# A two-layer transformer kernel on one core: block 0 prepared in pairs, keys loaded during the expert loop, first slab inside retention, statistics first

## The chip, the cores and the metric

The kernel runs on one core of one Trainium2 chip. The metric is the device time of one execution in microseconds (us); before and after are compared by medians of runs on the same chip.

## The reference, cut to what matters

Input x has 32 sequences of 64 tokens and 256 channels (2048 tokens); ctx has the same shape. Two layers, each a residual around an attention and a residual around a mixture of 16 experts with inner width 176:

```python
x = x + retention(layernorm(x), ctx, ctx)      # 2 heads of 128, scores summed over the batch,
                                               # group norm of O, relu gate, projection wo
x = x + moe6(layernorm(x))                     # top 6 of 16, softmax weights
x = x + attention(layernorm(x), ctx, ctx)      # 16 heads of 16, causal
x = x + moe4(layernorm(x)) + shared(...)       # top 4 in 2 of 4 groups, weights normalised
# an expert: silu(h @ w_gate.T) * (h @ w_up.T) @ w_down.T, times its combine weight
```

## The kernel before

The 2048 tokens are 16 tiles of 128 rows (NT = 16) in four blocks of four (TPB = 4). Five instruction streams (SyncE `sp` for loads, GpSimd `pool`, ScalarE `act`, VectorE `dve`, TensorE `pe`) are written out by hand, each in its own order, and wait for each other's semaphores. The stages are:

1. First norm, keys and queries of retention, one summed score matrix (to about 39 us).
2. Retention's loop, 16 tiles and a few turns to drain, to about 124 us. In turn i TensorE makes O of tile i-1 (L1374), value and gate of tile i (`values_and_gate`), turns wy of tile i-3 and projects tile i-4 (L1391). VectorE makes the product wy of tile i-1 (L991, L992), then the group norm's statistics of tile i (L996, L998), adds the projection to x (L1002) and takes x's statistics (`tile_stats`). GpSimd multiplies the gate by gamma and beta (L533, L534) and turns variance into a scale (L536 to L538); ScalarE applies it (L674). `norm_scale` on GpSimd turns four tiles' statistics into the next norm's scale. From turn 7 on the tiles of block 0 are normalised, turned one by one (`transposes(1, t)`), split into a rounded part and a rest (`high` on ScalarE, `low` on VectorE) and multiplied by the split router (`logits`). Blocks 1 to 3 go in pairs (`transpose_pair`, `copy_pair`, `native_logits`) with one plain product.
3. The slab loop, to 235 us: block 0 goes through all 16 experts densely, 22 slabs of 128 inner rows (STEPS = 22). Each step has a gate half and an up half (L1242 to L1244, three products of split operands each, `half`), ScalarE's silu (L711), VectorE's products (`sgc`, L1072, and h, L1077), the split of the next slab's weights (`split_up`, L1059) and the down product of the slab before (`down`). Slabs 0 and 1 are split on GpSimd (`first_up`, L544). Beside it blocks 1 to 3 are routed (`router_shift`, `places_of`, `row_places`) and GpSimd scatters their rows to a region per expert, 72 indirect DMAs (`send_rows`, L558). SyncE writes padding rows (`send_pads`, L407).
4. The first expert loop, 87 tiles of gathered rows, to 464 us (`expert_tiles(0)`): `load_rows` (L417, L418), turn (L1482), up product (L1491), silu, product, turn (L1500), down product (L1510), scaled copy to one of four buffers ys (L748), and a scatter that adds into a table in DRAM (L576). Tile i goes to table i%3 (SUMS = 3) and waits for scatter i-3. Before the loop stand `add_sum(0)` (L1054), block 0's statistics, `norm_scale(2, 0)`, two normalised tiles and the first queries. Keys of attention's tile 0 are loaded in the loop.
5. Attention, 16 tiles, to about 628 us. In turn i TensorE makes scores of tile i (L1544, L1547) from `keys_at(i)`, 1 MB loaded by `load_keys` (L438), values times probabilities of tile i-2 (L1576) and turns the probabilities of tile i-1 (L1589). VectorE masks (L1150) and reduces (L1154), normalises (L1159, L1161) and, by the table TAKEN, sums the tables of tiles 4 to 15 (`take_sums`, L1129, L1130) from a ring of loads (`load_sums`); GpSimd shifts (L598) and adds the result to x (L587). Values come in four loads (`load_values`, L442); tiles 4 and later need the last of them.
6. Shared experts as 12 slab steps, beside the routing of layer 1; then the second expert loop, 79 tiles with two tables (scatters at L616), and the last sums.

The order of the work is fixed by these queues. SyncE's part between the first expert loop and attention is:

```python
sp.wait_ge(ey_done, TILES[0])
load_keys(1)
load_values(0)
load_keys(2)
all_scattered(FIRST[1])
for t in range(TPB, 2 * TPB):
    load_sums(t)
```

## Time and profile before

| | |
|---|---|
| median of 3 runs | 925.31 us (925.09 to 928.49) |
| profiled execution | 927.17 us, span of its instructions 925.3 us |
| TensorE busy | 795.1 us (86%), mean granted clock 0.928 |
| VectorE, ScalarE, GpSimd busy | 481.5, 315.1, 516.1 us |
| DMA moved | 147.25 MB, mean 159 GB/s |

The span runs from the first to the last instruction of one execution; busy times are sums of instructions on one engine, and several engines are busy at once. The granted clock is the share of TensorE's full speed (2.4 GHz) that the chip let it have. A line such as L996 is a line of the kernel before.

### The profile page before, as it was taken

The page shows a single profiled execution, that of the slowest core. Times are in us where ns is not written, and L with a number is a line of the kernel's source. Part 1 is how long each engine was busy: PE and PEld are TensorE (multiplying, and loading weights), DVE is VectorE, ACT ScalarE, POOL GpSimd, SP SyncE. Part 2 cuts the span into 40 slices and gives each one's busy share as a digit, 9 for nine tenths or more (in the row PEclk, how much of TensorE's full clock was granted, in tenths as well). Part 3 has the DMA queues.
Part 4 walks back from the last instruction along what each step waited for, and adds up shares of the span by engine and source line. Part 5 has one row for each costly group of instructions (what it writes and reads, how often), then busy time and mean ns, then how long its engine had stood idle before and what let it go on. Part 6 is the DMA issues. An engine that isn't in the chain of part 4 may idle for free.

```text
span 925.3 us, 17234 instructions
## 1 busy us (share of the span) xinstructions
PE 795.1 (86%) x4397; PEld 588.1 (64%) x4417; DVE 481.5 (52%) x1333; ACT 315.1 (34%) x681; POOL 516.1 (56%) x495
## 2 busy tenths in 40 slices
PE   6877788999699999999966777769798999999980
PEld 3565667788477777777723445558675777777760
DVE  5365655776344444444446977635633444444434
ACT  4134354544133333333333435235221333333330
POOL 2166547777066666666633734567762666666660
PEclk9988889999799999999997979959999999999995
DMA  9900038797366776667589633219743666766658
GB/s 321 329 29 23 24 136 285 268 329 279 116 108 106 106 111 106 106 109 109 81 239 379 237 121 134 85 65 390 287 166 74 106 109 105 113 105 105 108 74 284
DMA packets 120715, 147.25 MB, mean 159 GB/s; under 512 B 34992, under 2 KB 105136, under 8 KB 118064
## 3 DMA queue, kind: packets, MB, share of 16 engines
q1 hardware_dynamic: 90192, 104.33, 36.1%
q0 software_dynamic: 30432, 41.83, 25.6%
q8 instruction: 42, 0.69, 0.3%
q14 instruction: 49, 0.40, 0.1%
HBM read 95.61 MB, written 58.49 MB: 167 GB/s over the span
## 4 chain that ended last, share of the span: by engine, by line
PE 50%; POOL 7%; DVE 7%; DMA 4%; issue 4%; SPq 2%; ACT 0%; POOLq 0%; DVEq 0%
PE psum L1491 22%; PE psum L1510 15%; POOL region L558 6%; PE psum L1482 4%; PE psum L1500 4%; PE psum L1547 2%; PE psum L1576 1%; DMA sums<-w_raw,meta 1%; DVE work L1150 1%; DVE x L1129 1%; DMA arena<-in_keys 1%; DMA arena<-last 1%; DMA last<-w_raw,meta 1%; DVE stats L832 1%; DVE smax L1154 1%
## 5 line engine op out<-in xcount | busy, mean ns | idle before, releaser
L1491 PE MATMUL psum<-arena,w_raw 128*128 x664 | 227.6, 466 | 1.6 <-DVE w_raw L1112 1.0
L576 POOL DMA_INDIRECT sums<-w_raw,meta x87 | 135.3, 1556 | 91.5 <-ACT w_raw L748 75.3
L616 POOL DMA_INDIRECT last<-w_raw,meta x79 | 123.0, 1557 | 90.7 <-DMA last<-w_raw,meta 34.1
L1510 PE MATMUL psum<-arena,w_raw 88*128 x664 | 170.6, 379 | 0.0
L558 POOL DMA_INDIRECT region<-arena,place_idx x136 | 138.3, 1017 | 40.9 <-issue 40.9
L1117 DVE COPY w_raw<-psum 88x256 f32<-88x256 f32 x166 | 69.8, 421 | 163.4 <-PE psum L1500 161.4
L1491 PEld LDWEIGHTS psum<-arena,w_raw 128*128 128x128 f32 x664 | 114.6, 193 | 38.7 <-issue 4.2
L748 ACT ACTIVATE w_raw<-psum,meta 128x256 f32<-128x256 f32 x166 | 78.7, 474 | 126.6 <-PE psum L1510 125.8
L1510 PEld LDWEIGHTS psum<-arena,w_raw 88*128 88x128 f32 x664 | 112.8, 190 | 9.2
L742 ACT ACTIVATE work<-psum 128x176 f32<-128x176 f32 x166 | 52.7, 318 | 170.0 <-PE psum L1491 170.0
L1112 DVE COPY w_raw<-psum 128x256 f32<-128x256 f32 x166 | 70.4, 424 | 73.5 <-PE psum L1482 73.5
L1500 PEld LDWEIGHTS psum<-ident,work 128*88 128x88 f32 x332 | 40.2, 122 | 46.6 <-issue 28.8
L598 POOL TENSOR_TENSOR work<-work,smax 128x1024 f32<-128x1024 f32 x16 | 30.4, 1902 | 69.2 <-DVE smax L1154 69.2
L1482 PE MATMUL psum<-ident,w_raw 128*128 128x128 f32 x332 | 64.5, 276 | 3.9 <-DMA meta<-region 3.5
L1500 PE MATMUL psum<-ident,work 128*88 128x128 f32 x332 | 63.4, 273 | 0.0
L1482 PEld LDWEIGHTS psum<-ident,w_raw 128*128 128x128 f32 x332 | 47.3, 144 | 21.9 <-issue 2.9
L1121 DVE TENSOR_TENSOR work<-work,psum 128x176 f32<-128x176 f32 x166 | 53.7, 324 | 6.7 <-ACT work L742 6.7
L1547 PE MATMUL psum<-arena,q_t 128*64 128x512 f32 x128 | 40.7, 719 | 18.4 <-DMA arena<-in_keys 11.5
L1242 PE MATMUL psum<-x_hi,w_hi 128*128 128x512 f32 x112 | 46.4, 415 | 3.0 <-DVE w_lo L1059 3.0
L1243 PE MATMUL psum<-x_lo,w_hi 128*128 128x512 f32 x112 | 44.8, 400 | 0.0
L1244 PE MATMUL psum<-x_hi,w_lo 128*128 128x512 f32 x112 | 44.7, 399 | 0.0
L1150 DVE SCALAR_TENSOR_TENSOR work<-psum,floor 128x1024 f32<-128x1024 f32 x16 | 19.5, 1219 | 28.3 <-PE psum L1547 28.1
(252 smaller groups left out, 1275.6 us busy)
## 6 DMA issues: line engine op xcount, KB each, us to landing
w_raw<-region SPq DMA_DIRECT2D x166, 128.0 KB
arena<-in_wexp SPq DMA_DIRECT2D x32, 608.0 KB
arena<-in_keys SPq DMA_DIRECT2D x16, 1024.0 KB, 4.9
w_raw<-in_w SPq DMA_DIRECT2D x25, 384.0 KB, 5.0
region<-xn SPq DMA_DIRECT2D x34, 144.0 KB, 1.8
last<-in_pad SPq DMA_DIRECT2D x2, 2176.0 KB, 19.8
arena<-in_vals SPq DMA_DIRECT2D x4, 1088.0 KB, 7.9
arena<-last SPq DMA_DIRECT2D x8, 512.0 KB, 6.6
```

Source lines behind the costliest of these rows:

```text
L558: pool.indirect_dma_start(region_d[layer], bass.IndirectOffsetOnAxis(ap=place_idx[:, t, k:k + 1], axis=0), row_buf[:, t, :], None).then_in ...
L576: pool.indirect_dma_start(sums_d[i % SUMS], bass.IndirectOffsetOnAxis(ap=meta[:, i % META, 0:1].bitcast(U32), axis=0), ys[:, i % YS, :], N ...
L616: pool.indirect_dma_start(last_d[i % 2], bass.IndirectOffsetOnAxis(ap=meta[:, i % META, 0:1].bitcast(U32), axis=0), ys[:, i % YS, :], None ...
L748: act.activation(ys[:, j % YS], bank[6 + j % 2][:, 0:D], ACT.Copy, scale=meta[:, j % META, 1:2]).then_inc(ey_evac, 1)
L1112: dve.tensor_copy(xTe[:, (i + 1) % 2], bank[(i + 1) % 2][:, 0:D]).then_inc(xt_evac, 1)
L1117: dve.tensor_copy(hTe[0:HALF_HID, j % 2], bank[4 + j % 2][0:HALF_HID, 0:D]).then_inc(eht_evac, 1)
L1121: dve.tensor_tensor(he[:, i % 2], sge[:, i % 2], bank[2 + i % 2][:, HID:2 * HID], ALU.mult).then_inc(eh_ready, 1)
L1482: last = pe.transpose(bank[t % 2][:, P * k:P * (k + 1)], xg[:, t % XG, P * k:P * (k + 1)], ident[:])
L1491: last = pe.matmul(bank[2 + i % 2][:, 0:2 * HID], xTe[:, i % 2, P * k:P * (k + 1)], experts[:, bass.ds(at[i] + 2 * HID * k, 2 * HID)], sta ...
L1500: last = pe.transpose(bank[4 + j % 2][0:HALF_HID, P * k:P * (k + 1)], he[:, j % 2, HALF_HID * k:HALF_HID * (k + 1)], ident[:])
L1510: last = pe.matmul(bank[6 + j % 2][:, 0:D], hTe[0:HALF_HID, j % 2, P * k:P * (k + 1)], experts[0:HALF_HID, bass.ds(at[j] + (2 * DK * HID + ...
L1547: last = pe.matmul(out[q], q_t[:, p, g, q], keys[:, g, b], start=False, stop=True, skip_group_check=True)
```

## The change

- VectorE takes the group norm's statistics of tile i ahead of the product of tile i-1.
- Block 0 is turned in two pairs and gets plain router logits; its two parts come from `high_pair` and `low_pair` out of the copied pair.
- Slab 0's gate and up halves stand in turns 17 and 18 of retention; `first_up(0)` moves to GpSimd's turn 12. In the slab loop `split_up` stands ahead of the product with the weights, `native_logits(2)` and `(3)` one step later, between gate and up, and block 1's places in step 1.
- `add_sum(0)`, block 0's statistics, `norm_scale(2, 0)`, the first normalised tiles and queries stand inside the first expert loop.
- The first expert loop adds into two tables. The keys of tiles 0, 1 and 2 are loaded during it, the latter two into the space of the slab weights and of x's parts; SyncE therefore waits for the last down product before it loads rows.
- After the loop SyncE first waits for the last scatters and loads sums, then values and keys 3 and 4; values 1 to 3 stand one key load later. In attention x's statistics stand ahead of the sums, and the shared slabs are split two or three turns later.

The diff, cut to its core (`x_split`, `keys_in` and `sums_in` are semaphores; some declarations and a moved copy of `first_up` and `half` are left out):

```diff
-SUMS = 3
-RING = 5
+SUMS = 2
+RING = 10
...
+        keys_1 = nc.alloc_sbuf_tensor_at("keys_1", [P, key_width], F32, offset=keys_1_at)
+        keys_2 = nc.alloc_sbuf_tensor_at("keys_2", [P, key_width], F32, offset=x_hi_at)
...
-            return ln == 1 and j > 0 or ln == 3 and j == NBLK - 1
+            return ln == 1 or ln == 3 and j == NBLK - 1
...
-                return bank[0][:, 0:D]
+                return bank[TILES[0] % 2 if t == 0 else 0][:, 0:D]
...
-            return bank[5] if t // TPB == 1 else bank[4]
+            return bank[5] if t // TPB < 2 else bank[4]
...
-            at = late if t == 0 else key_width * ((t - 1) % 2)
-            return arena[:, at:at + key_width]
+            if t < 3:
+                return (arena[:, late:late + key_width], keys_1[:], keys_2[:])[t]
+            return arena[:, key_width * (t % 2):key_width * (t % 2 + 1)]
...
+            def load_keys(t):
+                if t > 4:
+                    sp.wait_ge(s_done, t - 1)
+                sp.dma_start(keys_at(t), keys_d[t]).then_inc(keys_in[key_slot(t)], 16)
...
+            sp.wait_ge(down_done, STEPS)
...
-                if i == XG:
-                    sp.dma_start(keys_at(0), keys_d[0]).then_inc(first_keys_in, 16)
-            def load_keys(t):
-                at_least(sp, s_done, t - 1)
-                sp.dma_start(keys_at(t), keys_d[t]).then_inc(keys_in[t % 2], 16)
+                if i in (XG, 2 * XG, 3 * XG):
+                    load_keys(i // XG - 1)
...
             sp.wait_ge(ey_done, TILES[0])
-            load_keys(1)
-            load_values(0)
-            load_keys(2)
...
-            for m in range(SHARED_SLABS):
-                sp.dma_start(w_raw[:, m, :], w1_d[m]).then_inc(slab_in, 16)
-            for t in range(3, NT):
+            load_values(0)
+            load_keys(3)
+            load_keys(4)
+            for t in range(8, 11):
+                load_sums(t)
+            for t in range(5, NT):
                 load_keys(t)
-                if 3 < t < 3 + NBLK:
-                    load_values(t - 3)
-                if t + 5 < NT:
-                    load_sums(t + 5)
+                if t == 5:
+                    for m in range(SHARED_SLABS):
+                        sp.dma_start(w_raw[:, m, :], w1_d[m]).then_inc(slab_in, 16)
+                if t - 4 < NBLK:
+                    load_values(t - 4)
+                if t + 6 < NT:
+                    load_sums(t + 6)
...
+                if t == 12:
+                    first_up(0)
...
-            first_up(0)
...
-            norm_scale(2, 0)
...
+                if i == FIRST[0] + 6:
+                    norm_scale(2, 0)
...
-                if t in (5, 6):
-                    split_slab(t - 5)
+                if t in (8, 9):
+                    split_slab(t - 8)
...
+            def high_pair(t):
+                act.wait_ge(tr_evac[1], t + 2)
+                cols = slice(P * t, P * (t + 2))
+                act.copy(x_hi[:, 0, :, cols].rearrange("p k (u n) -> p k u n", u=2),
+                         xT_routed[:, t:t + 2].rearrange("p u (k n) -> p k u n", k=DK)).then_inc(tr_hi, 2)
+            NORMALISED = {7: (0,), 8: (1,), 9: (2, 3), 10: (4,), 11: (5,), 12: (6, 7)}
...
-                if PREP_FROM < i <= PREP_FROM + TPB:
-                    high(1, i - PREP_FROM - 1)
-                if PREP_FROM <= i < PREP_FROM + 2 * TPB:
-                    normalise(1, i - PREP_FROM)
+                if i in (10, 11):
+                    copy_pair(2 * (i - 10))
+                for t in NORMALISED.get(i, ()):
+                    normalise(1, t)
+                if i in (11, 12):
+                    high_pair(2 * (i - 11))
...
                         act.activation(sge[:, i % 2], bank[2 + i % 2][:, 0:HID], ACT.Silu).then_inc(esilu_ready, 1)
+                    if layer == 0 and i in (first + 10, first + 11):
+                        normalise(2, i - first - 10)
+                    if layer == 0 and i == last:
+                        queries(0)
...
-            for t in range(2):
-                normalise(2, t)
-            queries(0)
...
-                if i in (4, 5):
-                    slab_high(i - 4)
+                if i in (6, 7):
+                    slab_high(i - 6)
...
+            def low_pair(t):
+                dve.wait_ge(tr_hi, t + 2)
+                cols = slice(P * t, P * (t + 2))
+                dve.tensor_tensor(x_lo[:, 0, :, cols].rearrange("p k (u n) -> p k u n", u=2),
+                                  xT_routed[:, t:t + 2].rearrange("p u (k n) -> p k u n", k=DK),
+                                  x_hi[:, 0, :, cols].bitcast(F32).rearrange("p k (u n) -> p k u n", u=2),
+                                  ALU.subtract).then_inc(x_split, 1)
...
             for i in range(NT + 3):
+                if i < NT:
...
+                    dve.wait_ge(o_done, i + 1)
+                    chain(dve.bn_stats(gn_stats[:, p, :], bank[p][:, 0:D]))
...
+                    dve.bn_aggr(gn_mv[:, p, :], gn_stats[:, p, :]).then_inc(gn_var, 1)
...
-                if PREP_FROM < i <= PREP_FROM + TPB:
-                    low(1, i - PREP_FROM - 1)
+                if i in (12, 13):
+                    low_pair(2 * (i - 12))
...
+                if 2 <= m + 1 < STEPS:
+                    split_up(m + 1)
...
-                if 2 <= m + 1 < STEPS:
-                    split_up(m + 1)
...
-            add_sum(0)
-            dve.wait_ge(y_added, 1)
-            for t in range(TPB):
-                tile_stats(2, t)
...
+                    if layer == 0 and i == first - 1:
+                        add_sum(0)
+                        dve.wait_ge(y_added, 1)
+                    if layer == 0 and first < i <= first + TPB:
+                        tile_stats(2, i - first - 1)
...
-                chain(dve.tensor_tensor(x[:, t, :], x[:, t, :], sums[:, u, 0], ALU.add))
-                chain(dve.tensor_tensor(x[:, t, :], x[:, t, :], sums[:, u, 1], ALU.add))
...
+                for n in range(1, SUMS):
+                    chain(dve.tensor_tensor(x[:, t, :], x[:, t, :], sums[:, u, n - 1], ALU.add))
...
-                for t in TAKEN.get(i, ()):
-                    take_sums(t)
...
+                for t in TAKEN.get(i, ()):
+                    take_sums(t)
...
+            def half(m, out, base):
+                for k in range(DK):
+                    w = slice(base + P * k, base + P * (k + 1))
+                    last = three(out, (w_hi[:, m % 2, w], w_lo[:, m % 2, w]), (x_hi[:, 0, k], x_lo[:, 0, k]),
+                                 k == 0, k == DK - 1)
+                return last
+            def first_gate():
+                pe.wait_ge(x_split, 2)
+                pe.wait_ge(first_up_split, 1)
+                half(0, bank[0], 0).then_inc(gate_done, 1)
+            def first_half_up():
+                half(0, bank[2], DK * P).then_inc(up_done, 1)
...
-                if PREP_FROM + 1 < i <= PREP_FROM + 1 + TPB:
-                    logits(1, i - PREP_FROM - 2)
-                if PREP_FROM < i <= PREP_FROM + TPB:
-                    transposes(1, i - PREP_FROM - 1)
+                if i in (9, 10):
+                    transpose_pair(2 * (i - 9))
+                if i == 12:
+                    native_logits(0)
...
+                    first_gate()
+                if i == 18:
+                    first_half_up()
...
                 at_least(pe, silu_ready, m - 1)
-                half(bank[q], 0).then_inc(gate_done, 1)
-                if m == 0:
-                    pe.wait_ge(weights_ready, 1)
+                if m > 0:
+                    half(m, bank[q], 0).then_inc(gate_done, 1)
+                if m == 1:
                     places_of(1, 1)
-                if m == 1:
                     transpose_pair(2 * TPB + 2)
+                if m in (2, 6):
+                    native_logits(2 + m // 6)
...
-                half(bank[2 + q], DK * P).then_inc(up_done, 1)
+                if m > 0:
+                    half(m, bank[2 + q], DK * P).then_inc(up_done, 1)
                 if m == 0:
+                    pe.wait_ge(weights_ready, 1)
                     transpose_pair(2 * TPB)
-                if m == 1:
-                    native_logits(2)
...
-                if m == 5:
-                    native_logits(3)
...
+                    elif layer == 0 and i + 1 == end:
+                        pe.wait_ge(xt_evac, end - 1)
+                        transposes(2, 0)
...
-            transposes(2, 0)
-            pe.wait_ge(tr_evac[2], 1)
...
-                    if i == 0:
-                        pe.wait_ge(first_keys_in, 16)
-                    else:
-                        pe.wait_ge(keys_in[i % 2], 16 * (i // 2 + i % 2))
+                    pe.wait_ge(keys_in[key_slot(i)], keys_loaded(i))
...
```

## Rows read from the trace of the kernel before

**Rows 1.** The chain that ended last, by line, from the page.
```profile
PE psum L1491 22%; PE psum L1510 15%; POOL region L558 6%; PE psum L1482 4%; PE psum L1500 4%; PE psum L1547 2%; PE psum L1576 1%; DMA sums<-w_raw,meta 1%; DVE work L1150 1%; DVE x L1129 1%; DMA arena<-in_keys 1%; DMA arena<-last 1%; DMA last<-w_raw,meta 1%; DVE stats L832 1%; DVE smax L1154 1%
```

**Rows 2.** Timeline of one turn of retention: start us, us, engine, line.
```profile
74.68 0.42 DVE L996 BATCH_NORM_STATS2 gn_stats<-psum 128x6 f32<-128x256 f32 x1
...
76.68 0.56 ACT L674 ACTIVATE work<-psum,gn_below,gn_rstd 128x256 f32<-128x256 f32 x1 [1.33 <-POOL gn_below L538]
...
78.68 0.42 DVE L996 BATCH_NORM_STATS2 gn_stats<-psum 128x6 f32<-128x256 f32 x1
```

**Rows 3.** Windows in retention: us, busy time (instructions), granted clock, DMA.
```profile
66.20:83.30 17.10, 11.71 (x70) 9.12 (x69) 11.50 (x31) 8.48 (x22) 11.35 (x24) 0.98 0.00 1
83.30:102.80 19.50, 16.50 (x73) 13.45 (x73) 8.51 (x27) 7.26 (x20) 9.33 (x19) 0.75 0.08 27
110.50:123.70 13.20, 9.55 (x40) 6.90 (x39) 7.17 (x26) 4.28 (x10) 3.89 (x7) 0.61 0.00 0
```

**Rows 4.** The statistics of retention, all sixteen: ns, first and last start.
```profile
L996 DVE BATCH_NORM_STATS2 gn_stats<-psum x16: 419/423/432, 42.2 to 110.5; 128x6 f32<-128x256 f32 x16
```

**Rows 5.** Timeline from retention's last residual to the last row scatter.
```profile
123.24 0.42 DVE L1002 TENSOR_TENSOR x<-x,psum 128x256 f32<-128x256 f32 x1 [0.26 <-PE psum L1391]
...
126.22 1.29 POOL L544 TENSOR_TENSOR w_lo<-w_raw,w_hi 128x512 fp32r<-128x512 f32 x1
...
127.96 0.48 PE L1242 MATMUL psum<-x_hi,w_hi 128*128 128x512 f32 x1
...
132.12 1.47 POOL L558 DMA_INDIRECT region<-arena,place_idx  x1 [0.19 <-issue]
...
227.54 1.40 POOL L558 DMA_INDIRECT region<-arena,place_idx  x1 [0.31 <-issue]
```

**Rows 6.** Windows in the slab loop.
```profile
150.05:165.20 15.15, 12.76 (x79) 11.15 (x78) 7.93 (x30) 4.16 (x10) 11.70 (x12) 0.89 0.81 286
...
176.00:235.50 59.50, 58.38 (x354) 49.74 (x352) 43.59 (x103) 26.02 (x52) 41.33 (x39) 1.00 0.83 296
```

**Rows 7.** Waits between 124 and 240 us: total, times, longest.
```profile
PE psum L1242 <- DVE w_lo L1059: 3.0, 2, 1.5
...
PE psum L1277 <- DVE place_idx L945: 2.4, 1, 2.4
```

**Rows 8.** Timeline: first row load and fourth tile of both expert loops.
```profile
237.94 0.37 SPq L417 DMA_DIRECT2D w_raw<-region  x1
...
250.40 0.38 PE L1482 MATMUL psum<-ident,w_raw 128*128 128x128 f32 x2
...
694.59 0.36 SPq L417 DMA_DIRECT2D w_raw<-region  x1
...
704.97 0.38 PE L1482 MATMUL psum<-ident,w_raw 128*128 128x128 f32 x2
```

**Rows 9.** The chain's pieces at the attention's start: start us, us.
```profile
466.50 10.05 DMA sums<-w_raw,meta
...
484.84 8.35 DMA arena<-in_keys
...
506.43 1.22 DVE work L1150
```

**Rows 10.** VectorE's groups from 506 to 547 us.
```profile
L1129 DVE TENSOR_TENSOR x<-x,arena 128x256 f32<-128x256 f32 x5 | 8.5, 1703 | 0.0
...
L1130 DVE TENSOR_TENSOR x<-x,arena 128x256 f32<-128x256 f32 x5 | 4.2, 838 | 0.2
```

**Rows 11.** DMA issues, last number: median us from issue to landing.
```profile
arena<-in_vals SPq DMA_DIRECT2D x4, 1088.0 KB, 7.9
...
region<-arena,place_idx POOLq DMA_INDIRECT x136, 2.4
...
sums<-w_raw,meta POOLq DMA_INDIRECT x87, 4.1
last<-w_raw,meta POOLq DMA_INDIRECT x79, 3.9
```

61 lines of the change are left out of this document (30 added, 31 removed).

## The prediction

> **What bounds the kernel now.** I read the chain that ended last first [rows 1]: the reader is to see that TensorE's two expert products (L1491, L1510) hold 37% of the span, and that the rest is in small pieces: row scatters of GpSimd, adds of VectorE, landings of DMA. The change touches no product of the expert loops, where TensorE is busy without a gap, so anything gained or lost lies in four places between and before them. For these I read windows, then the timeline across each border.
>
> In retention no engine is full. From 66.2 to 83.3 us, four turns by the starts of L996, TensorE, VectorE and GpSimd are each busy for 11.4 to 11.7 us of 17.1, 2.9 us a turn where a turn takes 4.3 [rows 3]. One turn on the timeline says why: statistics at 74.68, GpSimd's scale, yn at 76.68, two products on VectorE, and only then the next statistics at 78.68 [rows 2]. It is a ring of 4.0 us through three engines, because VectorE's order puts the statistics of tile i behind the product of tile i-1. Turns 9 to 12 prepare block 0 with its split logits and take 6.5 us each [rows 3]. Sixteen statistics span 42.2 to 110.5, 4.55 us a turn [rows 4]. The slab loop runs at 4.25 us a step over its last 14 steps with TensorE full; steps 5 and 6 take 15.2 us instead of 8.5 [rows 6].
>
> **The change, part by part.**
>
> A, retention. Statistics first cuts the ring: tile i's statistics then need only bank i%2 free, so the chain passes two tiles at a time, 4.0 plus about 0.8 for the products of attention (L1374) for two turns, 2.4 a turn. The fullest engine is then the bound, 2.9 [rows 3]; with waits between engines I take 3.3. Fifteen turns make 49.5. Not hidden: the wait of GpSimd for norm_scale(1, j) at turns 7, 11 and 15, about 1.9 us each (from L1002's start at 123.24 to L544's at 126.22 less 1.1 for the add and its statistics, [rows 5]), and first_up(0), 1.29, now at turn 12: of these 7.0 I count 4.7, as its queue has some 0.3 us of slack a turn. VectorE's routing work and low_pair in turns 12 to 15: 3.5. With 0.5 for the start that is 58.2 against 68.3, so 10 less. Pairs replace four turns' waits for the split; they are inside that figure.
>
> The tail gives part back. L1391 of the last two tiles, and so x_added, now comes behind 12 products of slab 0 (six for the gate, six for up). A full step of 4.25 [rows 6] has 12 such products and 12 half as wide, so these take 2.8 at full clock and 5.6 at half; the tail ran at 0.61 of the clock, the third window of [rows 3]. TensorE idles before it and is denser after, so I take 3.3. Step 1's gate cannot profit: it waits for first_up(1), which stands on GpSimd behind norm_scale(1, 3), behind the last x: 123.24 to 127.96, 4.7 us, whatever slab 0 has done [rows 5]. And statistics moved forward lie about 1 us further from the product that follows. So the tail costs 4, retention nets 6 less. Bounds: 0 (every gain spent in the tail) and 14 (2.9 a turn and a full clock in the tail).
>
> B, slab loop. split_up before sgc takes away two waits of 1.5 for L1059, and native_logits moved behind the next gate takes away the 2.4 for place_idx and the slow clock behind it [rows 7]: steps 5 and 6 become 8.5 plus 2.9 of transposes, places and logits, 11.4 for 15.2. Together 6.8. But row loads also wait for GpSimd's 72 scatters, which start 4.2 behind step 1's gate and do not shorten: the last issued at 227.54 and landed 2.4 later, 102.0 behind that gate [rows 5, 11]. The slab route is now 110.0 (127.96 to 237.94, [rows 5, 8]) less 6.8, 103.2, so the loop still decides, with 1.2 to spare. The new down_done wait on SP is covered by the pads, for the load stands 2.5 behind the last product already. I take 6.5; bounds 3 and 8.
>
> C, into the expert loop. Statistics, norm and first queries leave the border and are spread in the loop. Layer 1's loop begins without them: from its first row load to its fourth tile 10.4 us, against 12.5 in layer 0 [rows 8]. 2 less. In the loop the added statistics (0.6), normalise (0.6) and one transposition pair fit in gaps of VectorE and ScalarE.
>
> D, two tables in place of three. Scatter i now waits for i-2. Turns of 2.49 us give 4.98 for a landing of 4.1; layer 1 already does this, at 3.9 [rows 11]. Three key loads of 1 MB share the engines and may hold up row loads and scatters; the four ys buffers give about 5 us. I count 1 more (0 to 3).
>
> The Trainium skill (DMA: Bandwidth & Descriptors, Queues, rings and completion order) has an engine alternate between queue rows packet by packet, so a key load on SP's row would not hold GpSimd's scatters back. The trace differs in one place: the last scatter, beside two key loads and the values, holds the chain for 10.05 us [rows 9]. By the page D would be 0, and the sum one less.
>
> E, start of attention. Before, keys 1 and 2 and values went out ahead of the wait for the last scatter, and sums could be issued only at 476.6 (466.50 and 10.05, [rows 9]). Now that scatter lands alone: 466.5, 0.4 for the one two before it, 4.1 [rows 11], so 471.0. Eight sum loads at about half a us of issue each, then values at 475.0 (landing at 480, the 5 us lying between one load alone and the median of 7.9, [rows 11]) and keys 3 at 483, where it landed at 493.2 [rows 9]. Forward from there: values by tile 0 at 480 to 482, its normalising 483, sums of tiles 6 and 7 485.5, norm_scale 487.5, normalise and transposition of tile 4 489, values by tile 1 491, probabilities turned 492, scores of tile 4 to 494.7. L1150 of tile 4 starts at 495 instead of 506.4 [rows 9]: 11.5 less, bounds 5 and 13.
>
> F, attention's turns 4 to 9. One of two adds goes. L1129 takes 1.70 and L1130 0.84 [rows 10]; statistics slip in ahead, while GpSimd shifts. Between 0.8 and 1.2 a turn, I take 1.0 for six turns. Against it: values(3) is now behind key 7, which waits for scores 5, and turn 6 needs it about 6.3 later, while a load by the median takes 7.9 plus 0.8 of issue: 2 back. Net 4 less, bounds 0 and 8.
>
> In the same place a rule can be weighed. L1129, two inputs in SBUF, takes 1.70 us while GpSimd works; the residual's add from PSUM takes 0.42 [rows 5, 10]. The Trainium skill (SBUF — State Buffer, Who interferes with whom) says such an instruction stands still until the GpSimd instruction that reads SBUF ends. The trace agrees. By it the add that stays keeps its wait, 1.2 a turn at most; without the rule it would be 2.1 and F nearer 8. It speaks against A too: denser turns put VectorE's wy products against GpSimd's gates more often.
>
> **The sum.** -6 -6.5 -2 +1 -11.5 -4 = -29. The profiled execution took 927.17 (span 925.3 and 1.9 around it): 898.2. The median of the runs is 925.31, 1.9 lower, so 896.
>
> **The rivals.**
> 1. Retention gives nothing. The denser turns wait for each other, by the lock just told, and slab 0 delays x_added by its full 5.6. For: clock 0.61 in that stretch and step 1's gate chained to the last x [rows 3, 5]. Against: VectorE is busy for only 2.9 us a turn. Time: 896 + 6 = 902, and 905 if it costs 3.
> 2. Attention's start stays bound by transfers: values, keys 3 and 4 and sums queue one behind the other, so that E is 5 and F 0: 896 + 10.5 = 906. For: 8.35 for keys 3 [rows 9]. Against: 2 MB of keys and a third of the sums have left the queue.
> 3. Everything goes at the fullest engine's rate: A 12, F 8, E 12.5: 896 - 6 - 4 - 1 = 885.
> 4. Slower: scatters of the first loop become the bound. Each waits for the one two before, so a landing of L us costs 87 x (L/2 - 2.49). At 4.1 it costs nothing; at 5.65 it eats the 29; at 6.0 it costs 44 and gives 940. For: 10.05 in the chain [rows 9]. Against: medians of 4.1 and 3.9 [rows 11], and that keys share only a dozen turns.
> 5. Gains that only shift waits, within 0.5%: the slab loop's gain is held by scatters, retention's by the tail and attention's by key loads.
>
> **How the numbers follow.** Forecast 0.60 (its own range 888 to 904), rival 1 0.14, rival 2 0.12, rival 3 0.08, rival 4 0.03, rival 5 0.03. The range 883 to 909 holds the forecast and most of rivals 1 to 3; the bounds of the parts taken all at one side would be 867 and 921, which is too unlikely. A measurement here tells 0.5% (4.6 us) from no change. Faster by more than that: 0.94; within 0.03; slower 0.03.
>
> **What would show it.** A: L996's 16 starts span about 58 us, and L1242's first two starts lie before the last L1002; the gap from that L1002 to the second slab's gate stays 4.7. B: no wait of L1242 for L1059 beyond 0.5, and 103 us from step 1's gate to the first row load. C: 10.4 from that load to the fourth tile. D: the first expert loop keeps 2.49 a tile, and scatters that wait for DMA without TensorE waiting. E: last scatter lands about 4 us after its start, first sum load near it, no wait of scores for keys over 2 us. F: one add a turn, turns of 5.8. I would be wrong if the retention turn stays near 4, if slab 0 stretches the tail, or if the first expert loop takes over 2.49 a tile.

## The result and the profile after

The changed kernel takes 913.06 us (median of 4 runs, 912.45 to 913.41) beside 926.90 us of the kernel before (4 runs, 925.09 to 930.25): a ratio of 0.9865, 95% interval 0.9832 to 0.9899. That is 13.8 us less where 29 were forecast, and outside the range of 883 to 909. The profiled execution took 913.41 us with a span of 911.6, at a mean granted clock of 0.93; before it was 925.3 at 0.928.

The page's chain by line shows what came forward. GpSimd's row scatters (L577, before L558) now hold 9%:

```profile
PE psum L1548 20%; PE psum L1567 15%; POOL region L577 9%; PE psum L1557 4%; PE psum L1536 4%; PE psum L1628 3%; PE psum L1599 2%; DMA arena<-in_vals 2%; PE psum L1286 1%; PE psum L1287 1%; PE psum L1288 1%; PE psum L1280 1%; PE psum L1450 1%; DMA x<-in_x 1%; DMA arena<-last 1%
```

Retention, the sixteen statistics (L1032, before L996), by the answer for that line, and then two windows (columns as in [rows 3]):

```profile
L1032 DVE BATCH_NORM_STATS2 gn_stats<-psum x16: 399/432/433, 42.0 to 103.5; 128x6 f32<-128x256 f32 x16
```
```profile
53.16:65.73 12.57, 11.35 (x64) 8.44 (x63) 10.29 (x29) 6.04 (x17) 11.22 (x23) 1.00 0.01 3
65.73:84.12 18.39, 11.56 (x58) 9.36 (x57) 8.07 (x21) 8.24 (x21) 11.56 (x23) 0.84 0.09 29
```

The last statistics start 7.0 us earlier than in [rows 4]. In the first window four turns take 12.57 us, 3.1 each, and TensorE and GpSimd work for 2.8 of them: that is the ring gone. In the second, three turns take 18.39 us with nearly the same work of TensorE, 11.56. The timeline inside it:

```profile
75.05 0.43 DVE L1032 BATCH_NORM_STATS2 gn_stats<-psum 128x6 f32<-128x256 f32 x1 [1.95 <-PE psum L1433]
...
78.89 0.42 DVE L1046 TENSOR_TENSOR x<-x,psum 128x256 f32<-128x256 f32 x1 [2.38 <-PE psum L1450]
...
81.95 0.60 ACT L665 ACTIVATE arena<-x,offset,rstd 128x256 f32<-128x256 f32 x1 [8.16 <-POOL offset L530]
82.45 0.35 ACT L697 COPY work<-psum 128x256 f32<-128x256 f32 x1
...
82.86 1.22 PE L1433 MATMUL psum<-work,arena 128*128 128x128 f32 x4 [4.01 <-ACT work L697]
...
84.12 0.43 DVE L1032 BATCH_NORM_STATS2 gn_stats<-psum 128x6 f32<-128x256 f32 x1 [4.13 <-PE psum L1433]
```

ScalarE stands at L665, tile 4's normalising, for 8.16 us; its copy for the next turn (L697) is queued behind, and TensorE and VectorE wait for that.

From retention's last add to the first row load, on the timeline (answers to [rows 5, 8]):

```profile
119.18 0.42 DVE L1046 TENSOR_TENSOR x<-x,psum 128x256 f32<-128x256 f32 x1 [0.65 <-PE psum L1450]
...
122.16 1.27 POOL L547 TENSOR_TENSOR w_lo<-w_raw,w_hi 128x512 fp32r<-128x512 f32 x1
...
123.48 0.79 PE L1286 MATMUL psum<-x_hi,w_hi 128*128 128x512 f32 x1 [2.19 <-POOL w_lo L547]
...
128.48 1.41 POOL L577 DMA_INDIRECT region<-arena,place_idx  x1 [0.34 <-DVE place_idx L989]
...
227.30 0.96 POOL L577 DMA_INDIRECT region<-arena,place_idx  x1 [0.30 <-issue]
...
231.45 0.37 SPq L429 DMA_DIRECT2D w_raw<-region  x1
...
242.41 0.38 PE L1536 MATMUL psum<-ident,w_raw 128*128 128x128 f32 x2
```

Step 1's gate (L1286) comes 4.5 us earlier than L1242 in [rows 5], waits 2.19 us for slab 1's low half, and its first product takes 0.79 us: half clock (from 123.48 to 127.50 the granted clock is 0.50). The last scatter is issued at 227.30 where it was 227.54 before, and lands 2.74 us later, at 230.04. The last slab product ended at 235.72 before, well behind that landing; now it ends at 227.97, ahead of it, so the scatter holds the first row load. The window of step 1, and the rest of the slab loop:

```profile
123.48:131.58 8.10, 8.10 (x35) 6.33 (x36) 5.39 (x15) 4.67 (x10) 4.32 (x5) 0.63 0.65 218
131.58:227.97 96.39, 93.70 (x574) 80.49 (x572) 69.98 (x175) 47.63 (x89) 75.36 (x70) 1.00 0.82 290
```

The chain's pieces at attention's start (answer to [rows 9]) and the DMA issues (answer to [rows 11]):

```profile
463.59 3.69 DMA sums<-w_raw,meta
...
471.12 7.39 DMA arena<-in_vals
478.55 3.24 PE psum L1628 x32
...
487.60 1.78 PE psum L1628 x32
...
499.09 10.64 DMA arena<-in_vals
509.77 3.23 PE psum L1628 x32
```
```profile
arena<-in_vals SPq DMA_DIRECT2D x4, 1088.0 KB, 9.5
...
sums<-w_raw,meta POOLq DMA_INDIRECT x87, 3.9
```

The last scatter of the first loop lands after 3.69 us where it took 10.05. But values 0 take 7.39, and values 3, issued at 499.09, 10.64.

**The prediction's terms against the two profiled executions**, each from the starts of the same instruction:

| term | forecast | measured | from |
|---|---|---|---|
| A retention, to step 1's gate | -6 | -4.5 | 127.96 to 123.48 |
| B slab loop, to the first row load, beyond A | -6.5 | -2.0 | 237.94 to 231.45 |
| C row load to fourth tile | -2 | -1.5 | 12.46 to 10.96 |
| D fourth tile to scores 0 on VectorE | +1 | +3.2 | 217.0 to 220.2 |
| E scores 0 to scores 4 | -11.5 | -8.6 | 39.0 to 30.4 |
| F scores 4 to the last scores | -4 | -0.5 | 88.0 to 87.5 |
| sum | -29 | -13.9 | span -13.7 |

### The profile page after: what moved, and what is told of

It reads as the page before. It is cut to its first block, busy times and chain, and to the rows that moved or that the text cites. A ratio compares the mean times of both kernels' runs of the same rounds, so it can differ in the third digit from the quotient of the medians.

```text
span 911.6 us, 17228 instructions
## 1 busy us (share of the span) xinstructions
PE 796.5 (87%) x4417; PEld 589.2 (65%) x4417; DVE 469.3 (51%) x1318; ACT 316.0 (35%) x681; POOL 522.2 (57%) x495
## 4 chain that ended last, share of the span: by engine, by line
PE 62%; POOL 13%; DVE 8%; DMA 6%; issue 6%; SPq 4%; ACT 1%; POOLq 0%; DVEq 0%; ACTq 0%
PE psum L1548 20%; PE psum L1567 15%; POOL region L577 9%; PE psum L1557 4%; PE psum L1536 4%; PE psum L1628 3%; PE psum L1599 2%; DMA arena<-in_vals 2%; PE psum L1286 1%; PE psum L1287 1%; PE psum L1288 1%; PE psum L1280 1%; PE psum L1450 1%; DMA x<-in_x 1%; DMA arena<-last 1%
## 5 line engine op out<-in xcount | busy, mean ns | idle before, releaser
L1548 PE MATMUL psum<-arena,w_raw 128*128 x664 | 227.0, 465 | 3.6 <-DVE w_raw L1151 2.0
L577 POOL DMA_INDIRECT region<-arena,place_idx x136 | 141.3, 1039 | 41.1 <-issue 40.7
L1567 PEld LDWEIGHTS psum<-arena,w_raw 88*128 88x128 f32 x664 | 112.8, 190 | 9.2
L617 POOL TENSOR_TENSOR work<-work,smax 128x1024 f32<-128x1024 f32 x16 | 30.4, 1903 | 50.4 <-DVE smax L1198 50.3
L1286 PE MATMUL psum<-x_hi,w_hi 128*128 128x512 f32 x112 | 47.7, 426 | 2.2 <-POOL w_lo L547 2.2
L1287 PE MATMUL psum<-x_lo,w_hi 128*128 128x512 f32 x112 | 46.2, 413 | 0.0
L1628 PE MATMUL psum<-arena,work 128*64 128x34 f32 x512 | 35.0, 244 | 12.8 <-DMA arena<-in_vals 11.3
L1628 PEld LDWEIGHTS psum<-arena,work 128*64 128x64 f32 x512 | 33.2, 159 | 15.6 <-DMA arena<-in_vals 11.8
```

The lines of the kernel that those rows point to most:

```text
L577: pool.indirect_dma_start(region_d[layer], bass.IndirectOffsetOnAxis(ap=place_idx[:, t, k:k + 1], axis=0), row_buf[:, t, :], None).then_in ...
L1286: pe.matmul(out, a[0], b[0], start=start, stop=False)
L1548: last = pe.matmul(bank[2 + i % 2][:, 0:2 * HID], xTe[:, i % 2, P * k:P * (k + 1)], experts[:, bass.ds(at[i] + 2 * HID * k, 2 * HID)], sta ...
L1567: last = pe.matmul(bank[6 + j % 2][:, 0:D], hTe[0:HALF_HID, j % 2, P * k:P * (k + 1)], experts[0:HALF_HID, bass.ds(at[j] + (2 * DK * HID + ...
L1628: last = pe.matmul(bank[1][S * b:S * (b + 1), VW * n:VW * (n + 1)], probsT[:, p, q], vals[:, 2 * j + b, n, :], start=True, stop=True)
```

## The experiments

Each edit is made to the changed kernel unless said otherwise. Ratios are to the kernel before, run beside it on the same chip; the changed kernel has 0.9865 and, run again, 0.9861. A ratio's 95% interval reaches 0.003 to 0.004 to either side, so a difference of 0.004 to 0.005 between two kernels is at the limit of what can be told apart, and less is not told apart. So stretches of the traces come first. They are gathered here (us from the span's start; "loop" is from the third Silu of the first expert loop to the last, 208.9 before; "tail" is from that last Silu to the first load of sums; the last three columns are attention's scores 0 to 4, 4 to 9 and 9 to 15, by VectorE's row maxima, L1198). The tail and the stretch from scores 0 overlap: scores 0 start 7.7 or 7.8 us behind the last Silu whatever the tail, in all kernels but g1_keys (12.3) and i1_values_first (11.2):

| kernel | last statistics | last add | last slab product ends | first row load | loop | tail | 0-4 | 4-9 | 9-15 | ratio |
|---|---|---|---|---|---|---|---|---|---|---|
| before | 110.5 | 123.2 | 235.7 | 237.9 | 208.9 | 15.8 | 39.0 | 40.7 | 47.3 | 1 |
| changed | 103.5 | 119.2 | 228.0 | 231.5 | 212.1 | 11.3 | 30.4 | 42.0 | 45.5 | 0.9865 |
| changed again | 102.5 | 117.8 | 225.9 | 229.6 | 211.4 | 11.3 | 30.4 | 42.2 | 45.0 | 0.9861 |
| e1_norm4 | 97.9 | 113.7 | 222.5 | 225.6 | 211.8 | 11.8 | 30.8 | 42.0 | 45.5 | 0.982 |
| e2_values | 103.8 | 119.5 | 228.3 | 231.4 | 210.7 | 10.3 | 30.8 | 34.9 | 46.2 | 0.9778 |
| e3_slab0 | 103.7 | 117.0 | 223.1 | 227.6 | 215.2 | 10.1 | 29.7 | 41.8 | 46.1 | 0.9802 |
| e4_stats | 111.6 | 126.5 | 235.5 | 239.1 | 211.2 | 10.1 | 28.3 | 41.7 | 45.4 | 0.9968 |
| g1_keys | 104.2 | 120.0 | 228.8 | 231.8 | 213.1 | 15.1 | 28.4 | 42.1 | 45.5 | 0.9906 |
| g2_up1 | 102.1 | 117.8 | 222.9 | 227.3 | 212.2 | 11.5 | 29.4 | 41.3 | 46.1 | 0.9812 |
| g3_values0 | 101.4 | 117.0 | 225.7 | 229.4 | 211.3 | 15.7 | 34.5 | 38.8 | 45.4 | 0.983 |
| h1_tables3 | 102.6 | 118.4 | 227.2 | 229.7 | 213.2 | 9.4 | 32.9 | 43.7 | 48.5 | 0.986 |
| h2_parts | 100.5 | 117.2 | 225.0 | 228.0 | 213.2 | 10.1 | 29.3 | 41.7 | 45.4 | 0.9843 |
| f4_three | 99.2 | 115.7 | 220.8 | 224.4 | 212.1 | 10.1 | 30.8 | 33.1 | 45.4 | 0.964 |
| f3_four | 99.6 | 112.8 | 218.5 | 222.0 | 210.9 | 12.2 | 30.6 | 34.3 | 46.0 | 0.9631 |
| i1_values_first | 101.2 | 116.9 | 225.6 | 229.3 | 211.0 | 14.8 | 28.1 | 42.1 | 45.4 | 0.9794 |
| i2_keys34 | 102.6 | 118.2 | 227.0 | 230.6 | 212.2 | 10.2 | 34.5 | 42.3 | 46.5 | 0.9887 |
| i3_best | 97.5 | 111.0 | 216.6 | 220.1 | 211.6 | 11.9 | 28.5 | 33.0 | 46.0 | 0.9629 |

**e1_norm4**: tile 4 is normalised a turn later.

```diff
-            NORMALISED = {..., 10: (4,), 11: (5,), 12: (6, 7)}
+            NORMALISED = {..., 11: (4, 5), 12: (6, 7)}
```

> The changed kernel, with ScalarE's normalising of tile 4 (L665) moved from turn 10 to turn 11, ahead of that of tile 5. Theory: the longest gap of retention after the change, 9.07 us between the statistics (L1032) at 75.05 and 84.12, is a loop of waits: ScalarE stands at L665 for GpSimd's offset of block 1 (8.16 us), which needs x of tile 7, whose product (L1450) stands on TensorE in turn 11, and ScalarE's own copies of turn 11 are behind L665. Without it the gap falls to 5 or 6, the last statistics of retention come 3 to 4 us earlier (103.5 to about 100), and since scatters start with retention's end, the first row load and the end come as much earlier: 909 to 910 us. Rival: GpSimd's norm_scale(1, 1), which waits for the same x ahead of its gates of turn 11, holds the ring as long by itself: the gap stays over 8 us and the time within 1 us of the changed kernel's 913.

907.94 us, interval 0.9788 to 0.9851. Its timeline:

```profile
75.38 0.43 DVE L1032 BATCH_NORM_STATS2 gn_stats<-psum 128x6 f32<-128x256 f32 x1 [1.94 <-PE psum L1433]
...
78.57 0.40 DVE L1032 BATCH_NORM_STATS2 gn_stats<-psum 128x6 f32<-128x256 f32 x1
...
80.75 1.09 ACT L665 ACTIVATE arena<-x,offset,rstd 128x256 f32<-128x256 f32 x2 [1.77 <-POOL offset L530]
```

The gap falls from 9.07 to 3.19 us, below the 5 to 6 expected, and the row load comes 5.8 us earlier. Part of the wait moves on: this gap and the next two take 14.6 us together (3.2, 5.0, 6.4) where the changed kernel took 20.5 (9.1, 6.6, 4.7). Other executions with this stretch of code unedited have 6.9 to 9.1 us in that gap, and against the second execution of the changed kernel (19.0 for the three) the last statistics come 4.6 us earlier and the last add 4.1; the ratio is 0.0045 lower, 4.2 us. So the edit is worth 4 to 5.5 us. GpSimd's norm_scale did not hold the ring for all of the gap: the rival falls. A word of the expectation was wrong: the wait was no loop, since the add it waited for (78.89) went on in its own time; ScalarE's copy was only queued behind it.

**e2_values**: values 1 and 2 are loaded behind the first seven tiles' sums, values 3 with keys 5.

```diff
+            load_values(1)
+            load_values(2)
             for t in range(5, NT):
                 load_keys(t)
+                if t == 5:
+                    load_values(3)
...
-                if t - 4 < NBLK:
-                    load_values(t - 4)
```

> The changed kernel, with the loads of values 1 and 2 issued right behind the first seven tiles' sums and keys 3 and 4, where SyncE's queue stands idle until scores 3, and values 3 right behind keys 5. Theory: attention's turn 7 takes 13.3 us where its neighbours take 6, because the products by tile 4's values (L1628) wait for values 3, issued behind keys 7 at 499.1; issued with keys 5 they land by about 497, the wait falls under 1 us, and the time falls by 6 to 7 us, to 906 or 907. Rival: the engines of the queue are full in that stretch, so that values only change places with keys 5 and the sums: the wait of L1628 goes, another for keys or for the adds L1174 comes, the gain is under 2 us.

904.53 us, interval 0.9743 to 0.9814. Scores 4 to 9 take 34.9 us instead of 42.0. Some of the rival is there too: turn 6 (the one that ends with scores 6) grows from 5.7 to 9.0, as keys 6 now take 10.8 us to land, but the net is 7.1, as the theory had it:

```profile
502.23 0.61 PE L1598 MATMUL psum<-cbig,identb 128*128 128x512 bf16 x1 [1.96 <-DMA arena<-in_keys]
```

**e3_slab0**: slab 0's gate and up products stand in step 0 again.

```diff
                     combine_weights()
-                    first_gate()
-                if i == 18:
-                    first_half_up()
...
+                if m == 0:
+                    first_gate()
```

(first_half_up() likewise stands ahead of transpose_pair(2 * TPB) in step 0.)

> The changed kernel, with the gate and up products of slab 0 back in step 0 of the slab loop, behind the last add to x. Theory of the prediction: these 12 products in retention's last turns delay the last x by about 3 us; without them the last add (L1046) starts at 116 to 117 instead of 119.2, GpSimd's scatters start 2 us earlier, and since scatters bind the first row load now, that load comes up to 2 us earlier although step 0 is longer: 911 to 913 us. Rival: the products fill time in which TensorE waits anyway, so the last add moves by under 1 us, step 0 takes 4 to 5 us more, steps up to the places of block 1 shift by as much, and the time is 915 to 918.

906.63 us, interval 0.9769 to 0.9835. The last add comes 2.2 us earlier as the theory had it (from the last statistics to it 13.2 us, where both executions of the changed kernel had 15.3 to 15.7), but the slab loop ends 4.8 us earlier, which neither expected (2.8 against the second execution). Two windows of this kernel, steps 0 and 1 and the steps behind, say why; compare the clock with 0.63 above:

```profile
118.20:126.65 8.45, 8.13 (x50) 6.34 (x48) 6.62 (x26) 6.50 (x12) 5.87 (x8) 1.00 0.54 185
126.65:223.13 96.48, 93.75 (x574) 80.52 (x572) 70.66 (x176) 48.32 (x90) 75.14 (x71) 1.00 0.86 296
```

Steps 0 and 1 together take 8.45 us at full clock; in the changed kernel step 1 alone takes 8.10. The first row load gains 3.9 us of it, for the last scatter (223.71, landed after 2.44) still ends behind the slab loop, here by 3.0 us. This execution then lost 3 us in the expert loop (215.2), where the others lost less with the same code.

**e4_stats**: statistics behind the wy products again.

```diff
             for i in range(NT + 3):
-                if i < NT:
-                    p = i % 2
-                    dve.wait_ge(o_done, i + 1)
...
                 if 1 <= i <= NT:
                     j = i - 1
...
                     dve.tensor_tensor(wy[:, p], wy[:, p], gate_b[:, p], ALU.add).then_inc(wy_ready, 1)
+                if i < NT:
+                    p = i % 2
+                    dve.wait_ge(o_done, i + 1)
...
```

> The changed kernel, with VectorE's statistics of tile i put back behind the products of tile i-1 (L1041, L1042); the pairs, slab 0 and everything else stay as changed. Theory: the order is what made the early turns of retention short (2.95 us in place of 4.0): turns 3 to 7 go back to about 4.0, the last statistics start 5 to 7 us later than 103.5, and the time is 918 to 920. Rival: the gain of retention came from block 0 being prepared in pairs (turns 9 to 12 took 6.5 us each before), and the short turns only wait longer at norm_scale; then the last statistics come under 2 us later, and the time is 913 to 915.

921.62 us (12 runs), interval 0.9943 to 0.9994, above the 918 to 920 expected. Early turns go back to 4.0 us, the last statistics come 8.2 and the row load 7.7 us later. The order of VectorE is what gave retention its gain; the pairs by themselves, with tile 4's wait still among them, gave nothing.

**g0_after**: no edit.

> The changed kernel as it is, on the same chip as the three runs beside it, so that each is compared with it and not only with the kernel before: a ratio near 0.9865 to the kernel before, the first row load about 231.5 us into the profiled execution, the longest gap of retention 9.1 and attention's turn 7 13.3 us. If the ratio comes out above 0.99 or below 0.98, single runs of this kernel differ by more than the effects looked for, and only stretches of the traces may be compared.

913.41 us against 925.34. The longest retention gap was 7.4 this time and turn 7 took 14.4, so traces of one kernel differ by 1 to 2 us in a stretch; smaller differences are not read below.

**g1_keys**: keys 0, 1 and 2 behind tiles 30, 50 and 70 instead of 4, 8 and 12.

```diff
-                if i in (XG, 2 * XG, 3 * XG):
-                    load_keys(i // XG - 1)
+                if i in (30, 50, 70):
+                    load_keys(i // 20 - 1)
```

> The changed kernel, with the loads of keys 0, 1 and 2 issued behind the row loads of tiles 30, 50 and 70 in place of 4, 8 and 12. The changed kernel took 2.6 us more than 2.49 a tile from 255.2 to 272.8, where TensorE waited for the rows' meta behind keys 1 and 2. Theory: row loads stand behind the key's 1 MB in SyncE's queue, and this holds TensorE up whatever the tile, so two or three stalls of about 1.2 us appear near tiles 32, 52 and 72 instead and the time stays (within 1 us of the changed kernel). Rival: it hurt only at the loop's start, where the row loads are hardly ahead of TensorE; placed later each key load is hidden and the time falls by 2.5 to 3 us.

917.58 us, interval 0.9872 to 0.994: slower than the changed kernel beside it by 0.0045 (4.2 us of medians). The loop is 1 us longer still, its tail takes 15.1 us, and scores 0 start 12.3 us behind the last Silu instead of 7.7. The loop's start was no cause. The trace shows what grew, counted from each tile's Silu to the issue of its scatter: 6.8 us in nearly the whole loop of the kernel before, 7 to 8 here ahead of keys 0, 11 behind them, 13 behind keys 1, 14 to 16 behind keys 2, and still 11.3 at the last tile. In the changed kernel, whose keys come early, the same distance is 13.1 at its most and 7.4 at the end. So with two tables a load of 1 MB pushes the scatters back, and in these two executions they recover only slowly.

**g2_up1**: slab 1's low half ahead of norm_scale(1, 3); up_high(1) moves out of the slab loop.

```diff
                 if i == NT // 2:
                     up_high(0)
+                if i == 13:
+                    up_high(1)
...
+            first_up(1)
             norm_scale(1, NBLK - 1)
-            first_up(1)
```

> The changed kernel, with the low half of slab 1's gate and up weights made earlier: ScalarE copies the high half in retention's turn 13, and GpSimd subtracts (L547) ahead of norm_scale(1, 3) instead of behind it. Slab 0 stays in retention's last turns. In the changed kernel TensorE waits 2.2 us for this product of GpSimd, and then runs step 1 at a granted clock of 0.63, where the kernel before had 1.0. Theory: without the wait step 1's gate starts about 2 us earlier and the clock stays up, so step 1 costs 3 us less at half clock; the slab loop ends 4 to 5 us earlier, 223 instead of 228, of which the first row load keeps 1 to 3, as scatters and pads hold it; 910 to 912 us. Rival: slab 0's products are themselves what delays the last x, the places of block 1 and so everything behind; then the slab loop ends under 2 us earlier.

908.06 us, interval 0.9781 to 0.9843. From last add to the slab loop's end the edit takes 105.1 us, where the changed kernel had 108.8 and 108.1. Its step 1:

```profile
119.66:126.43 6.77, 5.68 (x39) 4.40 (x37) 5.57 (x19) 5.60 (x11) 3.63 (x5) 1.00 0.58 198
```

**g3_values0**: values 0 ahead of the wait for the last scatters, as the kernel before had them.

```diff
+            load_values(0)
             all_scattered(FIRST[1])
             for t in range(TPB, 2 * TPB):
                 load_sums(t)
-            load_values(0)
```

> The changed kernel, with the load of values 0 issued ahead of the wait for the last scatters of the first expert loop (as the kernel before had it), while keys 3 and 4 stay behind the sums. In the changed kernel values 0 are issued at 471.1, and TensorE's products by tile 0's values wait for them until 478.6 and then run at half clock. Theory: one load of 1.1 MB delays the last scatter by 2 us at most, where two key loads and values delayed it by 6; values 0 land before 470, the products by them start at about 473, scores 3 come 4 to 6 us earlier than 24.1 us behind scores 0: 907 to 909 us. Rival: scatters wait behind any large transfer: the last one lands after 8 to 10 us as before, sums come as much later, and scores 4 lie within 1 us of the changed kernel's.

909.83 us, interval 0.9791 to 0.9868. The rival holds where it was looked for. The chain's piece, for the scatter beside the load:

```profile
456.25 8.02 DMA sums<-w_raw,meta
```

One load of values doubles a scatter's landing (3.7 to 8.0), the two behind it queue up, the tail takes 15.7, and scores 0 to 4 take 34.5. That its ratio is not above the changed kernel's comes from turn 7, 10.0 us instead of 13.3, which this edit was not made for: from the last Silu to the last scores it takes 126.4 us, the changed kernel 125.5.

**h1_tables3**: three tables of sums.

```diff
-SUMS = 2
-RING = 10
+SUMS = 3
+RING = 5
```

(and RING in place of RING // 2 wherever it stood.)

> The changed kernel, with three tables of sums again (SUMS = 3, RING = 5), so that each scatter of the first expert loop waits for the one three before, and VectorE takes two adds (L1174) a tile in attention's turns 1 to 9. Three key loads stay in the loop. Theory: with two tables a scatter late behind a key load holds the next ones; with three this ends: from the last Silu of the loop to the first load of sums 9.5 us (5.6 and a landing of 4) in place of 11.3, and the loop's stalls fall by about 1 of 2.6 us; against it turns 4 to 9 grow by the 5.8 us that one add less gave: 916 to 918 us. Rival: the add is hidden beside GpSimd's and TensorE's work of the turn and only the scatters count: 909 to 912.

915.23 us, interval 0.9835 to 0.9885: not told apart from the changed kernel by its ratio. In the trace the tail takes 9.4 instead of 11.3, as both had it, and the scatters stand 6.8 us behind their Silu again from the tenth tile on (at most 7.3 later), where the changed kernel's mostly stand 8 to 11 behind; but the loop is not shorter (213.2). Attention takes 125.2 us from scores 0 to 15 where the changed kernel took 117.8: turns without other waits go from 5.7 to 6.2, turn 4 from 6.3 to 8.1, turns 10 and 11 from 7.1 and 6.5 to 8.3 each. So one add less is worth 7 us in this trace, but only 1.7 of it between scores 4 and 9, the turns that the forecast counted. The profiled execution is the longest of its five (919.12 us), and the median does not show these 7 us.

**h2_parts**: keys 0, 1 and 2 in quarters, one behind each row load of tiles 10 to 21 (load_part loads one quarter; its definition is left out).

```diff
-                if i in (XG, 2 * XG, 3 * XG):
-                    load_keys(i // XG - 1)
+                if 10 <= i < 22:
+                    load_part((i - 10) // 4, (i - 10) % 4)
```

> The changed kernel, with keys 0, 1 and 2 loaded in quarters of 256 KB, one behind each row load of tiles 10 to 21, in place of three loads of 1 MB. Theory: the loop's stalls (2 to 3 us from the third Silu on, 6 in one execution) come from row loads and scatters that stand behind 1 MB; the same bytes in quarters fit between them, so that the stalls fall under 0.8 us and the time by 2 us, to 910 to 912. Rival: it is the bytes in all that hold the rows, not their order: the same 2 to 3 us, spread over twelve tiles.

912.99 us, interval 0.9809 to 0.9877. Eight small stalls of 0.1 to 1.2 us take the place of the two or three, and the loop takes 213.2: the rival holds, it is the bytes.

**f4_three** puts e1, e2 and g2 together, **f3_four** adds e3.

> The changed kernel with three of the edits tried before together: tile 4 normalised a turn later, values 1 to 3 loaded early, and the low half of slab 1 made ahead of norm_scale(1, 3); slab 0 stays in retention's last turns. If the three causes are independent, their gains add up: 4.5, 7 and 4, at the first row load 8 to 9 us (222.5 to 223.5 in place of 231.5) and in attention 6.4, so 898 to 900 us. Rival: the first row load is held by the pads or the scatters and not by the slab loop, so that two of the edits only overlap there: 902 to 904.

> As the kernel beside it, and slab 0's gate and up products put back in the slab loop. Theory: these products cost 2.3 us of the last x when they stand in retention's last turns, and once slab 1's low half is early nothing is gained by them, so the slab loop ends about as early as beside them or up to 2 us earlier: 897 to 900. Rival: with slab 1's low half early the products fill time in which TensorE idles, so that to put them back costs 2 to 4 us of the slab loop's end and 1 to 3 of the time.

896.12 and 894.64 us beside 927.98 of the kernel before: 0.964 (0.9612 to 0.9668) and 0.9631 (0.96 to 0.9662). The gains add up. With slab 0 back in its loop the slab loop ends 2.3 us and the row load 2.4 us earlier still, but the times can't be told apart.

**i1_values_first, i2_keys34, i3_best**: values 0 ahead of the sums; keys 3 and 4 behind sums 8 to 10 and a wait for the first product by values; f3_four and i1 together. The edits of i1 and i2:

```diff
+            load_values(0)
             for t in range(TPB, 2 * TPB):
                 load_sums(t)
-            load_values(0)
```
```diff
-            load_keys(3)
-            load_keys(4)
             for t in range(8, 11):
                 load_sums(t)
+            sp.wait_ge(pv_done, 1)
+            load_keys(3)
+            load_keys(4)
```

> The changed kernel, with values 0 issued right behind the last scatter's landing, ahead of the eight loads of sums instead of behind them. Theory: the 3.7 us of issues ahead of values 0 are what TensorE waits for; they land 3 us earlier (474 to 476 where the changed kernel had 478.6 with the last scatter at 463.6), the sums land 2 us later, which nothing needs before 484, and scores 3 and all behind come 2.5 to 3 us earlier: 910 us. Rival: VectorE's adds of tiles 4 and 5 (L1174) stand ahead of its work on scores 2 and now wait for sums; what values gain, the adds lose: within 1 us of the changed kernel.

> The changed kernel, with keys 3 and 4 issued behind sums 8 to 10 and only once the products by tile 0's values are done. Theory: values 0 share the DMA engines with 2 MB of keys issued half a microsecond behind them, and land after 7.4 us; alone with the sums they land after 5 to 5.5, so the products by values 0 (L1628) start 2 us earlier, while scores 3 now wait for keys 3, about 5 us behind those products' end: 912 to 915 us. Rival: the queue serves in order, values 0 take as long as before (7 to 7.5 us) because of the sums ahead of them, and scores 3 only come later: 914 to 916.

> The kernel with four edits (tile 4 normalised a turn later, values 1 to 3 early, slab 1's low half early, slab 0 in the slab loop), which took 0.963 of the kernel before, with values 0 issued ahead of the sums as well. Theory: 2.5 to 3 us less again, a ratio of 0.960 and 891 to 892 us where the kernel before takes 928. Rival: as for the first of these runs, no change: 0.963.

908.16 (0.9762 to 0.9827), 915.87 (0.9855 to 0.992) and 892.14 us (0.9589 to 0.9669). Values 0 land after 5.1 us in i1 and 5.0 in i3, where they took 7.4 behind the sums, and the products by them run at full clock, 1.85 us instead of 3.23. Scores 0 to 4 take 2.3 us less in i1 than in the changed kernel and 2.1 less in i3 than in f3_four; so values 0 were what attention waited for, and their place behind eight loads was part of it. The rest of the gain is spent as the rival had it, for VectorE's first add now waits for the sums (here i1, where the changed kernel waited 1.23):

```profile
472.97 0.42 DVE L1174 TENSOR_TENSOR x<-x,arena 128x256 f32<-128x256 f32 x1 [4.17 <-DMA arena<-sums]
```

The ratio of i1 is 0.0067 below that of the changed kernel, but its profiled execution does not show where: there the scatters stood 10.5 us behind their Silu at the loop's end, the tail took 14.8 us, and scores 4 came 39.3 us behind the last Silu where the changed kernel had 38.1. Nothing in the edit comes ahead of that: with one and the same code up to there, the scatters of the last tile stand 6.3 (i2_keys34) to 10.5 us behind. The ratio of i3 does not confirm a gain over f3_four. In i2 values 0 took 7.72 us to land without keys behind them, where they took 7.39 with them: keys 3 and 4 do not slow them, and its rival holds.

## Why the prediction was wrong, step by step

Most of the mechanisms that the forecast named were there; it missed what they uncovered. With four edits that take such waits away the kernel is 33 us of 928 faster (f3_four), but that figure is no confirmation of the 29, for the edits also take away costs that the forecast had counted in, such as 2 us for values 3 and slab 0 in retention's tail.

- **A, retention.** Right: the ring of 4.0 us came from VectorE's order (e4_stats), and free turns take 2.9 to 3.3. The failed step is "Pairs replace four turns' waits for the split; they are inside that figure". The change moved tile 4's normalising to the end of turn 10 on ScalarE, where it waits 8.16 us for an add of turn 11, with the copies of turn 11 behind it. I had counted GpSimd's wait of 1.9 there and not asked what is queued behind ScalarE's. The sixteen starts of the statistics span 61.5 us where 58.2 were forecast; with tile 4 a turn later they span 55.5 (e1_norm4), so this one wait, worth 4 to 5.5 us, is what A lacked. The tail cost 2.5 where 4 was forecast (from the last statistics to step 1's gate 20.0 us, 17.5 before); to the last add it cost 3.0, 2.2 of it by slab 0 (e3_slab0).
- **Step 1's gate.** "Step 1's gate cannot profit" was right, its price was not in the sum: with slab 0's products gone from the place of that wait TensorE stands for 2.19 us and step 1 runs at a granted clock of 0.63, where [rows 5] had it at 0.48 us a first product and full clock. The failed step is that this stall and the slow step behind it stand in no term of the sum. e3_slab0 and g2_up1 take them away in two different ways and both end the slab loop 3 to 5 us earlier.
- **B, slab loop.** 6.5 forecast, 2.0 measured. What the forecast named came: the two waits for L1059 are gone and steps 3 and 7, at whose ends they stood, take 4.24 us each instead of 5.91, 3.3 less for the 3.0 forecast; steps 5 and 6 gave 3.2 of the 3.8. Two losses stand against it. Steps 1 and 2 take 14.1 us together where they took 11.4, though native_logits(2), 1.85 us, only moved from one to the other: that is step 1's half clock, and block 1's places that came to it. Steps 8 and 9 take 0.9 more, not looked into. The rest is "the loop still decides, with 1.2 to spare": the scatters took 98.8 us from first to last where they had taken 95.4, the last of them landed 106.6 us behind step 1's gate instead of 102.0, and the row load came 3.5 us behind the last product instead of 2.2. In e1_norm4 a pad (issued at 222.39, landed after 1.74) held it instead, 3.1 us behind. Two or three chains end together there, and a shorter slab loop gets through only in part. The waits that went, in the trace of before, and the logits now in step 2:

```profile
145.27 0.50 PE L1242 MATMUL psum<-x_hi,w_hi 128*128 128x512 f32 x1 [1.51 <-DVE w_lo L1059]
...
171.13 0.50 PE L1242 MATMUL psum<-x_hi,w_hi 128*128 128x512 f32 x1 [1.51 <-DVE w_lo L1059]
```
```profile
132.98 1.85 PE L1321 MATMUL psum<-router,xT_routed 128*128 128x16 f32 x16
```

- **C** was right: 10.96 against a forecast of 10.4.
- **D** is mis-sized: 3.2 instead of 1. The Silus behind those at 256.8 and 268.0 come 1.3 and 1.4 us late, behind the key loads, and TensorE's gaps there are ended by the rows' meta. Later places and smaller pieces do not help (g1_keys, h2_parts). The page that I weighed here, the Trainium skill (DMA: Bandwidth & Descriptors, Queues, rings and completion order), has an engine alternate between queue rows packet by packet. I had read from it a D of 0 for GpSimd's scatters, as another row, and the trace differs from that reading: a scatter beside one load of values took 8.02 us instead of 3.7. And I had applied it to scatters alone; the row loads stand in SyncE's own row, behind the keys.
- **E** is mis-sized: 8.6 us instead of 11.5. The last scatter alone lands in 3.69 us and sums go out at 467.43, as forecast relative to it. "Landing at 480, the 5 us lying between one load alone and the median of 7.9" failed: values 0 took 7.39 behind eight loads of sums, and the products by them then ran at half clock (granted 0.50), 3.24 us instead of 1.78. Ahead of the sums values 0 take 5.1 and 5.0 and the products 1.85 (i1_values_first, i3_best).
- **F**: the gain came out near the forecast, in part by luck; the loss beside it did not. Turns without other waits take 5.7 to 5.9 us instead of 7.0 to 7.2, but a third table in the changed kernel puts only 0.5 of that back (h1_tables3), so most of the saving is not the add that went; what it is was not isolated. Without the wait for values 3 scores 4 to 9 take 34.9 instead of 40.7, 5.8 less, where 6 were forecast for six turns; 3.8 of it is turn 9 alone (12.7 to 8.9), which was in no term. And "2 back" for values 3 was 7: they landed after 10.64 us, not 7.9, and the products waited for all three loads of values by one count.

Of the rivals, the second (attention's start bound by transfers) comes nearest in F, 0.5 where it had 0; E, 8.6, lies between its 5 and the forecast's 11.5. The fifth is there in part: the slab loop's gain was held by scatters and F's by the values. The first is wrong: retention gained 7 us at its last statistics. The fourth, scatters as the bound of the first loop, is there in the small: with two tables they mostly stand 8 to 11 us behind their Silu after the key loads instead of 6.8. Between the last Silu and scores 0 this cost nothing in most executions and 3.5 us in one (i1_values_first), not 44. The forecast's outer bounds, 867 and 921, do not follow from its parts: all at one side they add up to 880 and 918. What stays open: why the chain of the same 72 scatters takes 95.4 us in the kernel before and 96.7 to 98.8 in the sixteen executions of the changed kernel and its variants, what shortened attention's turns beside the add, and how much of D could be had by keys on another queue, which was not tried.

## What to carry to other kernels

When a change shortens a ring of engines, go through each in-order queue that crosses it and ask what stands behind every instruction that waits for a later turn; here one normalising, placed a turn early on ScalarE, cost 4 to 5.5 us, and moving work out of a wait left TensorE idle in it, then slow. A transfer that is moved off the critical start has a new deadline: compute it with landings measured under the load that it will meet (7.4 and 10.6 us for 1.1 MB here), not with a median. And where several chains end within 2 to 4 us of each other, count the gain of one as at most the distance to the next.
